# Attention scores and key maxima on TensorE: the second pair's first product moved into the first pair's last round, and six PSUM banks that go round in the order they come free

## The edit

The first step of a unit (`p` = 0, scores of heads 0 and 1) now also begins the scores of heads 2 and 3: in its fourth round, where two row groups were empty, the first product of the second pair runs there (`ahead_of`). The second step then has three rounds: scores with products 1, 2 and 3 beside the maxima's 0, 1 and 2. This holds for g = 0 to 2. The second pair's two banks are taken, and waited for, ahead of that fourth round, while the first step still holds four, so all six banks are in use at once. The banks come from a queue in which a freed bank goes to the end, place 0 ahead of place 1; transposed maxima of sequences after the first, the four-head scores of g = 3 and the next sequence's transposes, router row and first two feed-forward products draw from the same queue, one bank each for those that are not scores. Besides, `ending` lists the routing of the previous sequence's second feed-forward (`GX`) in one chunk ahead of its combinations (`CB`), and `closing`, for the last sequence alone, has some items in another order.

```diff
--- before.py
+++ after.py
@@ -270,8 +270,9 @@
             out += added(i)
         out += scales(2, b, 1) + [("NO", 2, b, 4), ("NO", 2, b, 5)] + added(0) + added(1) + turn(4)
         out += added(2) + turn(5) + dot(1, b, 4) + added(3) + turn(6) + dot(1, b, 5) + scales(2, b, 0) + turn(7) + dot(1, b, 6)
-        out += dot(1, b, 7) + [("SC", 1, b, 1), ("NO", 2, b, 0), ("NO", 2, b, 1)] + layer(1, b, 4) + turn(0) + dot(1, b, 0)
-        out += turn(1) + dot(1, b, 1) + dot(1, b, 2) + dot(1, b, 3) + layer(1, b, 5) + [("SC", 1, b, 0)] + turn(2) + turn(3)
+        out += dot(1, b, 7) + [("NO", 2, b, 0), ("NO", 2, b, 1)] + layer(1, b, 4) + [("SC", 1, b, 1)]
+        out += dot(1, b, 0) + dot(1, b, 1) + dot(1, b, 2) + dot(1, b, 3) + turn(0)
+        out += turn(1) + layer(1, b, 5) + [("SC", 1, b, 0)] + turn(2) + turn(3)
         out += [("RT", 1, b, i) for i in range(NT)] + [("RF", 1, b)]
         order = (4, 5, 6, 7, 0, 1, 2, 3)
         out += [("GX", 1, b, i) for i in order]
@@ -282,7 +283,7 @@
         return out
 
     def ending(b):
-        out = [[("RF", 1, b)]] + [[("GX", 1, b, i), ("CB", 1, b, i)] for i in range(NT)]
+        out = [[("RF", 1, b)] + [("GX", 1, b, i) for i in range(NT)]] + [[("CB", 1, b, i)] for i in range(NT)]
         out[TC] += [("OUT", b, 0)]
         out[-1] += [("OUT", b, 1)]
         return out
@@ -355,27 +356,72 @@
 
+    ahead_of = {e: ("S", *e[1:4], 1) for e in beside if e[0] == "S" and e[4] == 0 and beside[e][0] == "MX"}
+    begun = set(ahead_of.values())
+
     banks, users, ring = {}, {}, {}
     before = {}
 
     def take(kind, first, size, count):
         ring[kind] = ring.get(kind, 0) + count
         return [first + n % size for n in range(ring[kind] - count, ring[kind])]
+
+    queue = list(range(6))
+
+    def from_queue(count):
+        own = queue[:count]
+        del queue[:count]
+        return own
+
+    def used_by(one):
+        for place, n in enumerate(banks[one]):
+            users[n] = (one, place)
+
+    def earlier_users(own):
+        return [users[n] for n in own if n in users]
 
     for e in sched:
         k = e[0]
         if e in beside_of:
             continue
-        if k in ("S", "MX"):
-            early = k == "MX" and e[2] == 0 and (e[3] not in (5, 6) or e[1] == 0)
-            own = take("H", 0, 8, 4) if early else take("N", 0, 4, 4) if k == beside[e][0] else take("A", 0, 6, 4)
+        if k == "S":
+            one = beside[e]
+            if e in begun:
+                banks[one] = from_queue(2)
+                before[one] = earlier_users(banks[one])
+                used_by(one)
+            else:
+                own = from_queue(4)
+                banks[e], banks[one] = own[0::2], own[1::2]
+                before[e] = earlier_users(own)
+                used_by(e)
+                used_by(one)
+
+            freeing = [banks[m][place] for place in range(2) for m in (e, one)]
+            if e in ahead_of:
+                second = ahead_of[e]
+                banks[second] = from_queue(2)
+                before[second] = earlier_users(banks[second])
+                used_by(second)
+            queue.extend(freeing)
+            continue
+        if k == "XT" and e[2] > 0 or k in ("T", "SC", "F") and e[1] == 0 and e[2] > 0 and (k != "F" or e[3] < 2):
+            banks[e] = from_queue(1)
+            before[e] = earlier_users(banks[e])
+            used_by(e)
+            queue.extend(banks[e])
+            continue
+        if k == "MX":
+            early = e[2] == 0 and (e[3] not in (5, 6) or e[1] == 0)
+            own = take("H", 0, 8, 4) if early else take("N", 0, 4, 4)
             banks[e], banks[beside[e]] = own[1::2], own[0::2]
         elif k == "XT":
-            own = banks[e] = take("N", 0, 4, 1) if e[2] == 0 else take("A", 0, 6, 1)
+            own = banks[e] = take("N", 0, 4, 1)
         elif k in ("PV", "DEN"):
             own = banks[e] = [6 + (k == "DEN")]
-        elif (k in ("T", "SC") or k == "F" and e[3] < 2) and e[1] == 0 and e[2] > 0:
-            own = banks[e] = take("F", 4, 2, 1)
         elif (k in ("T", "SC", "F") and e[1] == 0) or (k == "T" and e[1] == 1 and e[3] < TC):
             own = banks[e] = take("G", 0, 6, 1)
         elif (k == "T" and e[1] == 1) or k in ("LAT", "Q", "K", "V"):
@@ -872,14 +918,22 @@
                             for i, n in MAXIMA[u]:
                                 pe.wait_ge(kl_ready, nth["K", b, g, n])
                                 pe.wait_ge(ql_ready, nth["Q", b, g, i // TC])
-                    for t in range(4):
+                    if e in begun:
+                        for user in before[beside[e]]:
+                            pe.wait_ge(*freed(*user))
+                    for t in range(3 if e in begun else 4):
+                        if t == 3 and e in ahead_of:
+                            for user in before[ahead_of[e]]:
+                                pe.wait_ge(*freed(*user))
                         for n in range(len(SCORES[e[3]])):
                             for m in pair:
                                 for place in range(2):
                                     if m[0] == "S":
-                                        scores_pass(m, n, place, t)
+                                        scores_pass(m, n, place, t + (m in begun))
                                     elif t < 3:
                                         maxima_pass(m, n, place, t)
+                                    elif e in ahead_of:
+                                        scores_pass(ahead_of[e], n, place, 0)
                 elif k == "XT":
                     b, g, c = e[1:]
                     pe.wait_ge(max_ready, nth["MC", b, g, c])
```

## The computation

```python
def ffn(x, w_router, w_block):            # 768 of 1024 tokens are processed
    _, top_idx = jax.lax.top_k(jnp.einsum('bld,d->bl', x, w_router), k)
    processed = gelu(jnp.einsum('bkd,de->bke', take(x, top_idx), w_block))
    return x.at[batch_idx, top_idx].set(processed)

def attention(h, Wq, Wk_down, Wv_down, q_to_latent, v_up, Wout):   # 16 heads of 32, latent 64
    Q = (h @ Wq.T).reshape(b, t, 16, 32)
    latent_k, latent_v = h @ Wk_down.T, h @ Wv_down.T
    q_lat = einsum('bthd,hdl->bthl', Q, q_to_latent)
    logits = einsum('bthl,bsl->bhts', q_lat, latent_k) / math.sqrt(64)
    attn = softmax(where(causal, logits, -1e30))
    heads = einsum('bhtl,hld->bthd', einsum('bhts,bsl->bhtl', attn, latent_v), v_up)
    return heads.reshape(b, t, 512) @ Wout.T

x = x + 0.5 * ffn(layernorm(x), w_router, w_block)
x = x + attention(layernorm(x), ...)
x = x + 0.5 * ffn(layernorm(x), w_router, w_block)
```

## Where the time went without the edit

| | before |
|---|---|
| time, median of 3 | 2459.82 us (2458.97 to 2462.94) |
| the profiled execution: its own time, its span | 2468.05 us, 2466.3 us |
| TensorE busy (matmul) | 2265.4 us, 92% |
| VectorE busy | 1814.5 us, 74% |
| ScalarE busy | 1176.7 us, 48% |
| the chain that ended last | PE 74%, DVE 14%, issue 6%, ACT 5%, POOL 2% |
| granted TensorE clock, mean | 0.966 of full speed |

### One profiled run, no edit

How to read it: one execution, slowest core, us unless ns; L and a number is a source line. 1 busy time by engine, 2 the same in 40 slices (tenths; PEclk the granted TensorE clock), 3 DMA queues, 4 the chain that set the end, 5 groups by cost and what they waited for, 6 DMA issues and landing times.

```text
span 2466.3 us, 53118 instructions
## 1 busy us (share of the span) xinstructions
PE 2265.4 (92%) x21504; PEld 1393.1 (56%) x21504; DVE 1814.5 (74%) x5077; ACT 1176.7 (48%) x2070; POOL 396.3 (16%) x510
## 2 busy tenths in 40 slices
PE   5789999899998999999999999989998899988996
PEld 4554577445674456644665446754476545764455
DVE  7668767887678776787777876778767787677736
ACT  4245644456434563445534465345643456434542
POOL 2001211112102111111211102111111112111121
PEclk9889999899999999999999999989999899999998
DMA  3200021100202002020021101120021100201000
GB/s 132 103 2 2 2 94 44 70 2 19 86 35 70 2 19 86 35 70 3 32 73 52 53 2 59 48 82 22 2 78 61 69 2 2 90 14 70 2 2 34
DMA packets 69633, 106.42 MB, mean 43 GB/s; under 512 B 2576, under 2 KB 32784, under 8 KB 67344
## 3 DMA queue, kind: packets, MB, share of 16 engines
q1 hardware_dynamic: 69392, 103.03, 12.3%
HBM read 64.75 MB, written 37.75 MB: 42 GB/s over the span
## 4 chain that ended last, share of the span: by engine, by line
PE 74%; DVE 14%; issue 6%; ACT 5%; POOL 2%; DMA 0%; DVEq 0%; POOLq 0%; ACTq 0%
PE psum L783 28%; PE psum L796 18%; PE psum L896 10%; PE psum L903 9%; PE psum L799 4%; DVE psum L1041 4%; DVE part L1039 3%; ACT pr L763 2%; PE psum L825 2%; PE psum L810 2%; DVE nt_l L964 1%; DVE junk L989 1%; DVE junk L974 1%; DVE junk L991 1%; POOL x L656 1%
## 5 line engine op out<-in xcount | busy, mean ns | idle before, releaser
L763 ACT ACTIVATE pr<-psum 128x512 f32<-128x512 f32 x1152 | 617.6, 597 | 612.5 <-PE psum L799 612.4
L796 PE MATMUL psum<-qk,qk 32*128 32x512 f32 (+3 forms) x4608 | 519.7, 374 | 77.0 <-DVE part L1041 42.9
L1041 DVE CUSTOM_DVE_ANT_0 psum<-psum,mask_b 128x512 f32<-128x512 f32 (+3 forms) x1024 | 473.1, 522 | 136.8 <-PE psum L810 134.8
L796 PEld LDWEIGHTS psum<-qk,qk 32*128 32x128 f32 x4608 | 322.8, 189 | 409.9 <-DVE part L1041 162.1
L810 PE MATMUL psum<-qk,qk 32*128 32x512 f32 (+3 forms) x4608 | 519.4, 374 | 20.6 <-DVE part L1039 19.1
L1039 DVE TENSOR_REDUCE part<-psum 128x1 f32<-128x512 f32 x512 | 325.1, 681 | 62.4 <-PE psum L810 61.5
L810 PEld LDWEIGHTS psum<-qk,qk 32*128 32x128 f32 x4608 | 316.9, 189 | 45.5 <-DVE part L1039 22.8
L896 PE MATMUL psum<-pr,v_sb 128*32 128x512 f32 (+3 forms) x3072 | 317.6, 509 | 1.6 <-ACT ht L677 1.6
L903 PE MATMUL psum<-pr,ones 128*32 128x512 f32 (+3 forms) x3072 | 312.6, 502 | 0.0
L669 POOL TENSOR_SCALAR_AFFINE_SELECT pr<-pr 128x512 f32<-128x512 f32 x256 | 158.2, 637 | 922.9 <-ACT pr L763 922.9
L698 ACT ACTIVATE norm<-x,nmr,rstd 128x512 f32<-128x512 f32 x192 | 153.3, 816 | 156.4 <-DVE nmr L958 156.4
(11 more groups left out here) (109 smaller groups left out, 3307.8 us busy)
## 6 DMA issues: line engine op xcount, KB each, us to landing
x<-x_dram SPq DMA_DIRECT2D x16, 1024.0 KB, 6.8
spill_x<-x SPq DMA_DIRECT2D x16, 1024.0 KB, 4.7
x<-spill_x SPq DMA_DIRECT2D x16, 1024.0 KB, 6.5
out_dram<-x SPq DMA_DIRECT2D x14, 1024.0 KB, 5.0
w_h<-scratch_o SPq DMA_DIRECT2D x28, 256.0 KB, 3.1
w_l<-scratch_o SPq DMA_DIRECT2D x28, 256.0 KB, 3.4
w_h<-scratch_q SPq DMA_DIRECT2D x6, 1024.0 KB, 5.0
w_l<-scratch_q SPq DMA_DIRECT2D x6, 1024.0 KB, 6.9
```

Source lines behind the costliest of these rows:

```text
L763: nc.scalar.activation(pr_of(b, g, u)[:, 2 * p + place, :], bank(e, place), ACT.Exp, scale=SCALE).then_inc(exp_ready, 1)
L796: eng.matmul(o, (k_h, k_h, k_l)[t][own, P * j:P * (j + 1)], (q_h, q_l, q_h)[t][own, queries], start=(t == 0 and at == 0), stop=False, skip ...
L1041: m = nc.vector.tensor_tensor_reduce(scores, scores, mask_b[:, BANK - w:BANK], 1.0, FAR, ALU.add, ALU.max, top_of)
```

## A guess before measuring

TensorE, nearly always at work in the combined steps, was taken as the bound, VectorE following with room to spare. From 2459.8 us, 51 us came off and 6, 5 and 1 us went back: 2421 us, range 2407 to 2442 us.

## Measured

Run time went down by 3.1%.

The kernel after takes 2382.7 us (median of 4 runs, 2381.81 to 2386.42), beside 2459.39 us of the kernel before (2458.59 to 2462.94): ratio 0.9688, 95% interval 0.9672 to 0.9705. That is 77 us less, where 38 us were forecast.

The account below looks back on a forecast made before the run.

Parts of the forecast that it names:

- the round that the moved product frees: Second step, groups 0 to 2: one round fewer in each of 216 units, 0.235 us each, 51 us off TensorE's path.
- The other reordering I count as nothing: All reordering in the diff besides the moved product: no effect on the time, 0 us in the sum.
- TensorE's waits for VectorE: Existing waits, 42.9 us in 80 times, would grow by 5 us as VectorE, 80% busy or more, loses room.
- 12 us of lost gains: Set against the 51 us: 6 us rounds turned to waiting, 5 us growing waits, 1 us wait ahead of the fourth round.
- The rule that limits it: Second step: maxima complete after its third round, before and after; the next step can't start before VectorE frees the first place.
- one unit in nine: Where only 0.64 us of sums stands between steps, the freed round turns into waiting: 24 x 0.235 = 6 us lost.
- The wait put into the first step's fourth round: New wait for the second place of the step before, free ahead of the round; rarely binds, 1 us allowed.
- The strongest way to slower: Mid-step wait binds through VectorE work queued ahead of the second reduction: 0.35 us per unit, 76 us, 2485 us; slower 0.05.

## Review

### Why the prediction was right in direction and wrong in size

The forecast was 2421 us from 2460, with 2407 to 2442 us as range; the kernel takes 2382.7 us (2381.81 to 2386.42, ratio 0.9688 with the interval 0.9672 to 0.9705). The sum had one gain, the round that the moved product frees; the bank queue has no term in it, and the rest of the diff was put at nothing.

**The main cause of the 77 us is what the diff changes beside the moved product.** With eight rounds per unit kept (no product moved) and all else of the change made, the kernel took 2404.47 us (ratio 0.9766), 58 us below the kernel before. Moving the product adds 19 us to that. The shares depend on the order in which they are taken: with the old order of routing the moved product is worth 32 us (2437.09 to 2404.96 us), so 45 to 58 of the 77 us are not its own. Three parts make up the 58 us:

- The new order of the previous sequence's routing and combinations: 32.6 us with eight rounds (2437.09 to 2404.47 us) and 19 us with seven (ratio 0.9767 with the old order, 0.9688 with the new).
- The bank queue with the new closing: 25.7 us (2437.09 us, ratio 0.9898, with these two alone).
- Of these the closing is some 4 to 7 us (ratio 0.9703 with the old one against 0.9688, intervals overlapping; 6.6 us in the traces), so about 20 us are the queue's by difference. The queue wasn't timed by itself.

**"The other reordering I count as nothing" was the step that failed most.** The prediction put the other reordering at nothing and gave no reason; it read TensorE's waits, which don't name GpSimd. Measured, the new order of routing and combinations is worth 19 to 33 us. The chain is three engines long. GpSimd walks its list in order: before, it made five of the eight routing products, then stood 8.03 us for exponentials, because the next entry was a mask, and the other three products came behind the masks. GpSimd before:

```profile
445.42 4.20 POOL L656 TENSOR_SCALAR x<-x,gain,shift 128x512 f32<-128x512 f32 x5 [36.60 <-DVE gain L1006]
457.65 0.64 POOL L669 TENSOR_SCALAR_AFFINE_SELECT pr<-pr 128x512 f32<-128x512 f32 x1 [8.03 <-ACT pr L763]
458.27 1.52 POOL L656 TENSOR_SCALAR x<-x,gain,shift 128x512 f32<-128x512 f32 x2
```

VectorE's combination waited for such a product, and the maxima queued behind it on VectorE held TensorE's banks. VectorE and TensorE before:

```profile
459.14 1.18 DVE L1012 SCALAR_TENSOR_TENSOR x<-act_b,sel,x 128x512 f32<-128x512 f32 x1 [1.46 <-POOL x L656]
...
461.36 0.44 PE L796 MATMUL psum<-qk,qk 32*128 32x384 f32 x2 [1.62 <-DVE part L1041]
...
466.00 0.75 DVE L1012 SCALAR_TENSOR_TENSOR x<-act_b,sel,x 128x512 f32<-128x512 f32 x1 [1.87 <-POOL x L656]
...
467.80 0.58 PE L796 MATMUL psum<-qk,qk 32*128 32x256 f32 x2 [1.94 <-DVE part L1041]
```

After, all eight stand ahead of the masks, done in one go, and the combination behind the first mask waits for nothing:

```profile
438.69 7.31 POOL L702 TENSOR_SCALAR x<-x,gain,shift 128x512 f32<-128x512 f32 x8 [36.63 <-DVE gain L1060]
```
```profile
450.58 1.03 DVE L1066 SCALAR_TENSOR_TENSOR x<-act_b,sel,x 128x512 f32<-128x512 f32 x1
```

Such waits of VectorE stand in attention's first group of each sequence but the first, 14 in all, in every kernel with the old order (23.8 us before, 24.4 us with eight rounds and the bank queue, 19.4 us with seven) and in none with the new. The prediction let TensorE's waits for VectorE (42.9 us in 80 times) grow by 5 us as VectorE loses room, and missed that part of them could be taken away: all idle time of TensorE before its score products was 77.0 us before, 61.7 us with the queue and the closing alone, 44.6 us with the new order of routing too, and 63.6 us once the product was moved as well (83.8 us with the product moved and the old order).

**Part of the gain is clock.** In 15 us of the fourth sequence's first group the granted clock was 0.77 before and 1.00 after (windows view, before and after; the clock is the third number from the end), and over the run it rose from 0.966 to 0.975:

```profile
1055.00:1070.00 15.00, 13.32 (x158) 7.15 (x154) 10.19 (x39) 5.22 (x10) 4.77 (x8) 0.77 0.30 95
```
```profile
1033.00:1048.00 15.00, 14.42 (x245) 7.80 (x237) 12.14 (x52) 7.97 (x16) 3.53 (x5) 1.00 0.61 210
```

Before, the dip came behind a wait of TensorE of 1.7 us: the granted clock was 0.50 from 1060 to 1064 us, 1.2 GHz in place of 2.4. In the second sequence it came behind the waits of 1.62 and 1.94 us above, and was 0.54 from 468 to 475 us. The dip is also gone with seven rounds and the old order of routing (1.00 at the same place of the fourth sequence, longest such wait 1.5 us), and with eight rounds and the new order. With eight rounds and the old order, the queue and the closing alone, it is there (0.89, longest wait 1.8 us). So one repair suffices for the clock.

An estimate from the mean granted clock of all executions of each kernel, (1 - clock) times the time, puts the loss to the lower level at 76 us before (0.969), 69 us with the queue and the closing alone (0.9715), 59 us with the moved product added (0.9755), 55 us with the new order added (0.977) and 56 us with both (0.9765). By this some 20 of the 77 us are clock, and the two repairs share 11 us of it. They gain 13 us less together than the sum of each alone (32.6 + 32.1 - 52), so the clock accounts for most of that; that it is all of it isn't shown.

**The moved product was mis-sized the other way.** 216 rounds at 0.235 us, 51 us, less 12 us of lost gains, made 39 us; it is 19 us on top of the rest, and 32 us with the old order of routing. On top of the rest, then, 32 us of the 51 are lost and not 12: 19 us more of waiting before TensorE's score products (44.6 to 63.6 us) are most of it. The round itself was right: a one-segment unit's second step fell from 2.12 to 1.90 us. The rule that limits it was also in the prediction, that the maxima are complete behind the third round in either kernel, so that VectorE frees the first place at a fixed distance from the step's start. But it was given to one unit in nine, on the strength of one wait behind a short stretch of sums. It holds in all three units with two segments, since VectorE needs two reductions there for the first place. In the fourth sequence's second and third group the three (units 5, 6 and 8) gained 0.00, 0.05 and 0.08 us each, and the others 0.15 to 0.23 us, but for one that lost 0.17 us (why is open). With VectorE relieved of the second segment's maxima the three gain 0.25, 0.22 to 0.28 and 0.36 us, and the moved product is worth 41.8 us (2404.16 us with eight rounds, 2362.41 us with seven). The Trainium skill, "TensorEngine Tiling (Array Packing)", section "PSUM Bottleneck", says that packing speeds up TensorE but not the reading of PSUM, and that after a fourfold speedup of TensorE "PSUM copy may become bottleneck"; by that, these runs agree, with a maximum in the copy's place and no such factor measured.

**What held.** The wait put into the first step's fourth round, allowed for with 1 us, hardly binds: in the second and third group that step takes 1.12 to 1.20 us in one-segment units after and 1.12 to 1.14 us before, and all first steps together took 1.5 us more than with eight rounds. The strongest way to slower, 76 us of such waits, didn't come. That the kernel got faster, and that the product pays at all, was right by its reason; that the time fell by twice what was forecast was not.

**One more term put at nothing.** The new closing has 8.9 us in the trace between the two kernels and 4 to 7 us by putting it back: the wait of 6.16 us for the router's scores is gone with it.

**What stays open.** The queue's share by place is read from aligned traces only. The 6.5 us that the moved product costs outside the first three groups have no cause yet. Whether the return of banks in the order of their freeing matters, or only that all six are shared, wasn't tried.

### What to carry to other kernels

Price every part of a diff, reorderings too, and follow a wait through all engines that it passes: a product on GpSimd behind a mask that waits for ScalarE was a wait of VectorE, then of TensorE, and with eight rounds a lower clock too, and putting it ahead in the list was worth 19 to 33 us. When a stage's pace is set by a consumer at a fixed distance behind its input, taking work out behind that input gains little or nothing: count such stages by the consumer's instructions per bank (here every unit with two segments), not by where a wait already shows. Let stages that follow each other share one pool of banks, since a ring of its own can hand the next stage the bank that was used last.

### What the runs showed of the hardware

- The lower clock came behind waits of TensorE no longer than 1.1 to 1.9 us, but not each time: behind 1.09 us of waiting for banks the granted clock was 0.50 for two us in one sequence, and 16 products took 2.70 us in place of 1.50; in another sequence the same wait brought no dip. Behind a wait of 1.7 us it was 0.50 for four us.
- Products of one row (the subtraction of the maximum) in two row groups and of 32 rows in the other two start together (446.95 both): the step that got the two extra products takes 1.13 us, and 1.12 us without them.
- The engine that the profile names for a wait on several semaphores can be the wrong one: a wait of 0.64 us put down to ScalarE shrank to 0.38 us by taking work from VectorE alone.
